# Causal attention: the product with the values in one part behind unit 7 instead of two parts behind units 3 and 7

### Which function is being tuned?

```python
def attn(x, wq, wk, wv, wo):                 # x: (4, 512, 1024), 32 heads of 32
    q, k, v = proj(wq), proj(wk), proj(wv)   # (B, heads, T, 32)
    q, k = rope(q), rope(k)
    scores = einsum('bnth,bnsh->bnts', q, k) / sqrt(32)
    scores = where(tril(ones(T, T)), scores, -inf)
    a = softmax(scores, axis=-1)
    out = einsum('bnts,bnsh->bnth', a, v)
    return out.transpose(0, 2, 1, 3).reshape(B, T, C) @ wo.T
x = x + attn(layernorm(x), ...)
x = x + cross_attention(layernorm(x), ctx_1024, ...)
x = x + ffn(layernorm(x), ...)
```

### Which lines change?

The schedule of TensorE within an iteration of causal attention is a table from the unit to the column groups that come behind it. Before, groups 0 and 1 come behind unit 3 and groups 2 and 3 behind unit 7. After, all four come behind unit 7, one after the other. Instructions, operands, buffers and semaphores are the same; the last iteration's product, after the loop, is not touched.

```diff
@@ stage_b
     SC_BANK = [n % 3 for n in range(NB - 1)] + [1]
     T_BANK = [n % 4 for n in range(NB)]
 
-    VALUES_AT = {3: (0, 1), 7: (2, 3)}
+    VALUES_AT = {7: (0, 1, 2, 3)}
     SPREAD_AT = 11
     INVERT_AT, OUT_AT, SCALE_AT = 3, 11, 15
```

### What does the profiler show before the change?

How to read it: one execution, slowest core, us unless ns; L and a number is a source line. 1 busy time by engine, 2 the same in 40 slices (tenths; PEclk the granted TensorE clock), 3 DMA queues, 4 the chain that set the end, 5 groups by cost and what they waited for, 6 DMA issues and landing times. The chain is left out here.

```text
span 3012.4 us, 56738 instructions
## 1 busy us (share of the span) xinstructions
PE 2933.8 (97%) x20474; PEld 2213.0 (73%) x20474; DVE 2286.2 (76%) x5291; ACT 2123.3 (70%) x4002; POOL 559.2 (19%) x575
## 2 busy tenths in 40 slices
PE   7999999989999999999999999999999999999998
PEld 6887788866666787777777777777777777777765
DVE  6444444189989555888888888888888888888756
ACT  2211211099999312999999999999999999999875
POOL 1220121033322000212112121212121121212022
PEclk9999999999999999999999999999999999999999
DMA  5343444278777596312212122213121121212051
GB/s 186 113 147 115 136 131 132 77 188 195 188 181 174 171 276 203 71 36 57 49 44 62 36 71 67 71 36 71 36 60 47 45 62 36 71 36 60 23 149 78
DMA packets 304756, 300.22 MB, mean 100 GB/s; under 512 B 16160, under 2 KB 233440, under 8 KB 304224
## 3 DMA queue, kind: packets, MB, share of 16 engines
q1 hardware_dynamic: 304480, 296.59, 36.6%
HBM read 204.25 MB, written 92.27 MB: 98 GB/s over the span
## 5 line engine op out<-in xcount | busy, mean ns | idle before, releaser
L1300 PE MATMUL d_T<-feed_ident,d_prob 128*128 128x128 f32 x6144 | 838.3, 273 | 1.4 <-ACT d_PT L1404 0.8
L1393 ACT ACTIVATE d_prob<-d_prob,dsmall_nmax 128x1608 f32<-128x1608 f32 x512 | 836.1, 1633 | 0.6 <-DVE dsmall_nmax L1460 0.6
L1300 PEld LDWEIGHTS d_T<-feed_ident,d_prob 128*128 128x128 f32 x6144 | 732.8, 141 | 57.3 <-issue 11.9
L1404 ACT ACTIVATE d_PT<-d_T 128x512 f32<-128x512 f32 x1024 | 596.1, 594 | 149.7 <-PE d_T L1300 148.7
L1460 DVE CUSTOM_DVE_ANT_0 d_prob<-d_SC,cross_mask 128x804 f32<-128x804 f32 x512 | 508.8, 994 | 173.4 <-PE d_SC L1283 173.4
L1460 DVE CUSTOM_DVE_ANT_0 d_prob<-d_SC,cross_mask,dsmall_nmax 128x804 f32<-128x804 f32 x512 | 535.6, 1046 | 0.1
L1322 PE MATMUL ffn_O<-d_PT,near_V 128*32 128x512 f32 x3072 | 408.7, 604 | 0.0
L773 ACT ACTIVATE b_prob<-b_prob,b_nmax 128x128 f32<-128x128 f32 (+3 forms) x512 | 284.6, 563 | 99.5 <-DVE b_nmax L818 96.6
L1471 DVE COPY d_PT<-d_T 128x512 f32<-128x512 f32 x512 | 351.1, 686 | 4.7 <-PE d_T L1300 4.7
L1283 PE MATMUL d_SC<-cross_K,feed_Q 128*128 128x402 f32 x1024 | 320.3, 394 | 4.3 <-DVE dsmall_nmax L1460 3.9
L1283 PE MATMUL d_SC<-cross_K,qs_Q 128*128 128x402 f32 x1024 | 319.7, 393 | 0.0
(11 more groups left out here) (200 smaller groups left out, 4251.7 us busy)
## 6 DMA issues: line engine op xcount, KB each, us to landing
cross_kraw<-in_ctxT SPq DMA_DIRECT2D x128, 201.0 KB, 3.7
a_wraw<-in_wqkvT SPq DMA_DIRECT2D x48, 512.0 KB, 6.0
qk_hi<-a_st_hi SPq DMA_DIRECT2D x64, 256.0 KB, 2.4
qk_lo<-a_st_lo SPq DMA_DIRECT2D x64, 256.0 KB, 2.3
a_x<-in_x SPq DMA_DIRECT2D x16, 512.0 KB, 4.4
v_dram<-a_vst SPq DMA_DIRECT2D x32, 256.0 KB, 2.3
feed_K<-qk_hi SPq DMA_DIRECT2D x32, 256.0 KB, 7.0
feed_K<-qk_lo SPq DMA_DIRECT2D x32, 256.0 KB, 7.0
```

Source lines behind the costliest of these rows:

```text
L1300: last = nc.tensor.transpose(T[:, b, c * P:(c + 1) * P], prob[:, n % RING, (4 * g + c) * P:(4 * g + c + 1) * P], ident[:, :])
L1393: nc.scalar.activation(prob[:, n % RING, :], prob[:, n % RING, :], ACT.Exp, bias=nmax[:, s, 1, n:n + 1], scale=-1.0, accum_out=rsum[:, s, ...
L1404: nc.scalar.activation(PT[:, qt % 2, 4 * g:4 * g + 4, j * P:(j + 1) * P], T[:, slot_of(use), :].rearrange("p (c t) -> p c t", t=P), ACT.Co ...
```

### How fast was the old version?

| | |
|---|---|
| time, median of 3 runs | 3019.37 us (3013.74 to 3021.86) |
| profiled execution, its own time | 3014.33 us |
| its span | 3012.4 us, 56738 instructions |
| TensorE busy | 2933.8 us (97%) |
| VectorE busy | 2286.2 us (76%) |
| ScalarE busy | 2123.3 us (70%) |
| mean granted TensorE clock | 0.996 of full speed |
| causal attention (products with the values) | from 620.0 us to about 1004 us |

### What happened to the run time?

Run time stayed within half a per cent, up by 0.45%.

The kernel with all four column groups behind unit 7 takes 3030.4 us (median of 6, 3028.5 to 3032.2), beside 3017.55 us for the kernel before measured with it. The ratio is 1.0045 with a 95% interval of 1.0033 to 1.0058: slower by 12.9 us (by the interval, 10.0 to 17.5 us).

A forecast was written before the change was run, and what follows sets the result against it. The prediction took no engine as full, the loop losing time where TensorE is away on the values and VectorE runs out of scores. 31 iterations at 0.75 us more each, 23 us, gave 3042 us, range 3027 to 3053.

The forecast's parts named there:

- the mechanism: Causal attention loop: TensorE's absence on the values outlasts VectorE's remaining work, so VectorE idles; 0.86 us behind unit 3 before.
- the price of an iteration: Causal attention loop: each iteration loses 0.6 to 0.86 us, taken as 0.75 us, 23 us in all.
- The gap behind unit 3 goes, and the part behind unit 7 was free: VectorE's 0.86 us gap behind unit 3 disappears; remaining work already covered the 0.86 us part behind unit 7.
- VectorE's backlog should still be about 1.2 us behind unit 7: At the start of the part behind unit 7, VectorE's remaining work, set by the banks, stays about 1.2 us.
- One part of 1.71 + 0.86 = 2.57 us: Behind unit 7, TensorE's two parts on the values join into one lasting 2.57 us.
- VectorE's gap grows by 0.86 us and an iteration costs 0.6 to 0.86 us more: Behind unit 7, VectorE's gap reaches 1.72 us; an iteration loses 0.6 (by ScalarE) to 0.86 us (by VectorE).
- ScalarE waits about 1.0 us for the finished product: ScalarE's copy-out, 1.61 us into the part behind unit 7, waits about 1.0 us, in place of missing 0.36 us.
- In twelve undisturbed units the queues fill further and cover the long part: Rival: fuller queues before ScalarE regain its idle 0.6 us an iteration, 19 us in all, giving 3001 us; faster 6%.

### Why was the prediction right, and which term was too large?

The prediction said slower, at 3042 us in a range of 3027 to 3053 us. The kernel takes 3030.4 us, 12.9 us more than before where about 23 us were forecast. The direction and the mechanism held; the price of an iteration was too large, 0.75 us where 0.49 us was measured. The reasoning itself gave 19 to 27 us, which does not hold the measured 12.9 us; only the wider stated range does, near its lower end. The iteration before was put at 12.1 us and is 12.27 us, on which the forecast does not rest.

**The main cause.** In causal attention TensorE feeds VectorE, which feeds ScalarE. The product with the values takes TensorE away for 2.36 us in one piece, where it was 1.71 and 0.86 us in two. VectorE has work in hand for part of that and then waits: 1.52 us once an iteration, in place of 0.86 us. An iteration takes 12.76 us, in place of 12.27 us. Over 30 of them that is 14.7 us; in the two profiled executions less delay by late keys gives 1.8 us back, and the stage is 12.9 us longer. The trace shows this in both kernels, and experiments isolate the length: the same single part moved behind unit 3 leaves the same 1.51 us gap and gives 3034.3 us, beside 3015.6 us for the kernel before on that chip, and two parts cut otherwise (group 0 behind unit 3, groups 1 to 3 behind unit 7) give 12.27 us an iteration and 3016.3 us, as before.

**"The gap behind unit 3 goes, and the part behind unit 7 was free"**: right. No gap is left behind unit 3, and the short part had left none in the kernel before. What made it free is its distance: VectorE had 1.30 us of work left when it began. In a kernel with group 0 behind unit 3, group 1 behind unit 5 and groups 2 and 3 behind unit 7, VectorE has 1.00 us left there, and that same 0.86 us part leaves a gap of 0.21 us.

**"VectorE's backlog should still be about 1.2 us behind unit 7"**: right, 1.21 us (the part starts at 965.76, VectorE's last work ends at 966.97 us). VectorE's next pass starts 0.35 to 0.36 us after the end of a part, so a gap is the length of the part less 1.21 - 0.36 = 0.85 us. That is the 0.85 us of this text.

**"One part of 1.71 + 0.86 = 2.57 us"**: too long by 0.21 us. The single part takes 2.36 us. In the same way group 0 alone is 1.06 us and groups 1 to 3 alone 1.50 us, 2.56 us together. These listed durations run to the end of a part's last matmul, which the profile models and which overlaps the next scores by 0.06 to 0.07 us. Counted from the start of a part to the start of the next scores, TensorE is away for 1.64 and 0.79 us in the kernel before and for 2.30 us after: 0.13 us are saved, and the other 0.08 us were overlapped already. The Trainium skill, page "TensorE: Matmul & The Clock Gate", section "Single matmul latency", gives a single bf16 matmul a fixed time of roughly 175 ns beyond that of its columns. If each part pays such a time once, merging two would save about 0.18 us, an estimate from that page. The 0.21 us of the listed durations is of that size, for f32 operands; no run shows what it is made of.

**"VectorE's gap grows by 0.86 us and an iteration costs 0.6 to 0.86 us more"**: this is the term that was mis-sized. It took the 0.86 us that groups 2 and 3 need alone; joined to another part they keep TensorE away only 2.30 - 1.64 = 0.66 us longer, and VectorE's gap grew by that 0.66 us. Of it another 0.17 us came back, for which the prediction had no term. The parts delay the transposes too, and VectorE's first copy of transposed blocks after a gap waits for them. In the kernel before, behind unit 3:

```profile
968.12 0.38 PE L712 MATMUL b_T<-feed_ident,b_prob 128*128 128x128 f32 x2
...
968.54 0.42 DVE L828 COPY b_PT<-b_T 128x256 f32<-128x256 f32 x1
...
970.77 0.42 DVE L818 CUSTOM_DVE_ANT_0 b_prob<-b_SC,feed_causal 128x256 f32<-128x256 f32 x1
```

and in the kernel after, over four units that no part disturbs:

```profile
961.73 0.42 DVE L818 CUSTOM_DVE_ANT_0 b_prob<-b_SC,feed_causal 128x256 f32<-128x256 f32 x1
...
964.30 0.42 DVE L818 CUSTOM_DVE_ANT_0 b_prob<-b_SC,feed_causal 128x256 f32<-128x256 f32 x1
...
964.65 0.42 DVE L828 COPY b_PT<-b_T 128x256 f32<-128x256 f32 x1
```

Before, the copy starts 0.51 us after the pass that ends the gap (968.03 to 968.54, when the transposes end at 968.50), and four units take 970.77 - 968.03 = 2.74 us. Undisturbed, a copy starts 0.35 us after its pass and four units take 964.30 - 961.73 = 2.57 us. The kernel before paid this 0.17 us behind unit 3 and the kernel after does not. Behind unit 7 a late copy costs nothing more: from the pass of unit 13 to that of unit 1 it takes 3.33 us before, 3.34 us after, and 3.32 us in the kernel with the whole product behind unit 3 and nothing behind unit 7. So 0.66 - 0.17 = 0.49 us, and 31 times 0.75 us should have been 30 times 0.49 us, 14.7 us. The kernel with the single part behind unit 3 bears this out: there the 2.74 us stay, and the iteration is longer than before the change by the whole growth of the gap, 12.91 - 12.27 = 0.64 us.

**"ScalarE waits about 1.0 us for the finished product"**: the wait was there but took 0.65 us, and it was no cause. With the single part behind unit 7 and the copy-out moved one unit later, the wait before it vanished, an equal wait of 0.65 us appeared at the next instruction that needs TensorE, and the iteration stayed at 12.76 us (3030.2 us). ScalarE is 92 to 93% busy in the loop after and still does not set its length, since it starves in the wake of VectorE.

**"In twelve undisturbed units the queues fill further and cover the long part"**, the way to 3001 us: it did not happen. VectorE has 1.21 us of work left after twelve units without a part, as it has 1.20 us before the part behind unit 3, 1.30 us four units after a part, and 1.00 us two units after one. More time between parts does not raise it; two units are too little. TensorE cannot run further ahead because it waits for score banks, about 70 us in causal attention in both kernels. The Trainium skill, page "Perfetto Trace Analysis", section "Optimization Strategy", says that the same gap returning on an engine that should be saturated can mean that there is too little PSUM or SBUF for the next tile. This trace agrees in form, with 1.51 to 1.52 us in every iteration looked at; a fourth score bank was not tried, so the banks as the bound are read from the trace's waits and the schedule and not shown by a run.

**What stays open**: why the gap behind unit 7 in the kernel with group 0 behind unit 3 and groups 1 to 3 behind unit 7 is 0.56 us and not 0.65 us. VectorE has 1.30 us of work left there, and 1.50 + 0.36 - 1.30 = 0.56 us, but no run isolates why it is 0.1 us more than the 1.21 us elsewhere. The 0.17 us of the late copy is read from traces and not forced by a run of its own.

### What carries over to other kernels?

When an engine that feeds a ring of buffers is lent to another job, each absence costs its length less the work its consumer has in hand; read that backlog once from a gap (length of the part less the gap) and size the parts by it. Cut too fine and too close the parts cost again, because each part adds its own time (here 0.2 us), each gap costs a little beyond its length (here 0.09 us), and the backlog needs units in between to come back: two parts four units apart gave 12.27 us an iteration in either split, one part 12.76 us, three parts two units apart 12.59 us. A wait at one instruction of a downstream engine is no cause until moving that instruction has been tried.

### What did the runs show that was not expected?

- The backlog is used up and takes time to come back: the same 0.86 us of matmuls behind unit 7 cost VectorE nothing four units after a 1.71 us part, and 0.21 us two units after a 0.85 us part.
- Merging two streams of matmuls saved 0.21 us of listed TensorE time (0.13 us from start to start), and splitting the product into three parts cost as much again: 2.36 us in one, 2.57 us in two, 1.07 + 0.85 + 0.86 = 2.78 us in three.
- Late keys differ from execution to execution and not with the length of the loop: two kernels with the same 12.76 us an iteration had one long iteration of 13.43 and of 15.34 us, one with 12.27 us had 15.26 us, and the one with 12.91 us had none.
